# Five edits in a two-layer kernel of attention and mixture of experts on one core

## The chip, the cores and the metric

The kernel runs on one core of a Trainium2 chip, in one launch. The metric is device time in microseconds (us), the median of several runs. A core has five engines with queues of their own: TensorE (PE, with its weight loads shown apart as PEld), VectorE (DVE), ScalarE (ACT), GpSimd (POOL) and SyncE (SP), which here issues DMAs only. They run side by side and meet at semaphores. TensorE's clock has two levels, 1.2 and 2.4 GHz; the granted clock of a stretch is given as a share of the higher one. "fp32r" is a rounded 32-bit type for matmuls.

## What is computed

```python
x = x + 0.5 * _L0_ffn_ref(_layernorm(x), ...)      # 8 experts, 2 of them per token, and a shared one
x = x + _L0_attn_ref(_layernorm(x), ...)           # 16 heads, scores of a 2nd-order expansion of exp
x = x + 0.5 * _L0_ffn_ref(_layernorm(x), ...)      # the same weights again
x = x + 0.5 * _L1_ffn_ref(_layernorm(x), ...)      # 160 experts, 8 of them per token, and a shared one
x = x + _L1_attn_ref(_layernorm(x), ...)           # 8 heads, softmax, low-rank projections
x = x + 0.5 * _L1_ffn_ref(_layernorm(x), ...)
```

x is 16 batches of 256 tokens of 128 numbers, 32 tiles of 128 tokens in all. All of it is float32 within a tolerance.

## The kernel before

Everything of x stays in SBUF. Each engine runs a fixed list of instructions; the lists at the end of the source (sync, tensor, scalar, vector, gpsimd) call one function per stage, and the order inside a stage is written out by hand. The numbers of lines are those of the kernel before.

**First MoE** (twice, before and after the first attention). ln0_* normalise 32 tiles, turn them (L390) and multiply them by the router (L395). VectorE adds ScalarE's copies hnT_upper and hnT (L403, L404), GpSimd makes hnT_lower. router0_vector (L412) takes all 32 tiles at once: largest values (L421), picks (L425), a sigmoid on ScalarE (L446), normalised weights, their square root on ScalarE (L448), and a corrected root (L437 to L441). TensorE turns the weights (L463), ScalarE copies them (L453), SP stores them to the DRAM tensor roots (L470). experts0_sync then loads for each expert its weights (L498) and spreads its row of roots over all partitions (L503), three buffers deep. The experts run for two halves of 16 tiles; every matmul is three products of rounded upper and lower parts in fp32r (L514 to L516, L527 to L532).

**Attention of layer 0** (attn0_*). For each of 16 batches there are 8 steps, one per pair of heads. In step p TensorE makes the scores of the next pair (L1096, L1097) and weighs values with those of this pair (L1113); ScalarE squares scores (L1204) and takes sums (L1212), VectorE masks (L1302) and divides (L1316, L1320). Two pairs of results are turned together (turn_duo, L1121), copied (L1217), and after the last the output projection of the batch runs (L1148). In between, the list places work for later batches: turning their tokens (L1128), projections of queries and keys (L1135), values (L1141). Queries and keys are split into three bf16 parts (first_parts L1229, split_rest L1309, second_parts L1234, third on GpSimd L1292), which SP bounces through DRAM (L1279) and stacks by 12 DMAs into q_rows and k_rows (L1077); then SP issues a fill of zeros for the second MoE (L652). Scores of a batch wait for its stack.

**Second MoE** (groups_*, twice, each in two halves r of 16 tiles). GpSimd scatters token rows into DRAM by expert (L1049), groups of tiles are computed, stored, and GpSimd gathers 8 rows for each token, one indirect DMA per row and tile (L1061), into three buffers yr. combine (L988) on VectorE adds them with their gates into x by eight dependent instructions (L998). The sums of r = 1 stand in the first half of layer 1's attention, one at the end of each batch, and the last eight behind the router of r = 2. The sums of r = 0 and r = 2 stand between groups, those of r = 3 at the end.

## Time and profile before

| | us |
|---|---|
| median of 3 runs (2487.73 to 2492.45) | 2489.69 |
| the profiled execution | 2487.82 |
| its span, first to last instruction | 2485.8 |
| busy in the span: PE, DVE, ACT, POOL | 1617.4, 1544.5, 870.2, 1130.4 |
| mean granted TensorE clock | 0.809 |

Busy shares are means over stages with different limits. The chain that ended last is followed back through releasers, so its shares tell which engine sets the end in each stage. A row of a timeline has start, duration, engine, line, operation and tiles; the bracket at its end is idle time of that engine before it, and who ended that. Durations of matmuls hold a drained end that the next one overlaps; costs are better read from start to start.

### The profile page before, as it was taken

Reading aid. Unit: us, or ns where it says so; the run is one execution under the profiler, and the core shown is the slowest. Engines: PE = TensorE matmul, PEld = TensorE weight load, DVE = VectorE, ACT = ScalarE, POOL = GpSimd, SP = SyncE. Lnnn points to the kernel's source line nnn. Section 1 sums busy time; section 2 is a strip of 40 time slices with the busy share of each in tenths; the row PEclk is TensorE's granted clock in tenths of the full one; section 3 lists DMA queues with packets and bytes.
Section 4 is the critical chain, followed back from the end, with each engine's and each line's share of the span. In section 5 each row is a group of like instructions: output and inputs, shape, how many; then the busy total and the mean of one; then the engine's idle time right before and its main releaser. Section 6 shows DMA issues by size and latency. Waiting matters only on the chain.

```text
span 2485.8 us, 42729 instructions
## 1 busy us (share of the span) xinstructions
PE 1617.4 (65%) x12518; PEld 1311.2 (53%) x12518; DVE 1544.5 (62%) x5426; ACT 870.2 (35%) x1805; POOL 1130.4 (45%) x1159
## 2 busy tenths in 40 slices
PE   3886888888886874457767757750675776777100
PEld 3564777777775653346656645540454665666100
DVE  5464444445454779747767766773796677677333
ACT  2673455455434644112221217720682221212000
POOL 1341000000002337777646634417774773765576
PEclk9897899999986987678887868875898888878555
DMA  9854977777703622479989855401444997998321
GB/s 339 213 131 80 142 130 128 132 127 129 128 26 86 130 76 95 133 235 321 303 256 298 275 164 109 89 12 52 136 121 131 306 318 263 306 281 259 98 60 56
DMA packets 363822, 414.73 MB, mean 167 GB/s; under 512 B 49668, under 2 KB 298440, under 8 KB 363592
## 3 DMA queue, kind: packets, MB, share of 16 engines
q1 hardware_dynamic: 281576, 323.85, 49.5%
q0 software_dynamic: 32768, 67.17, 9.1%
q10 hardware_dynamic: 49248, 20.99, 3.4%
q8 instruction: 102, 1.67, 0.3%
q14 instruction: 128, 1.05, 0.2%
HBM read 237.49 MB, written 174.33 MB: 166 GB/s over the span
## 4 chain that ended last, share of the span: by engine, by line
PE 38%; DVE 23%; POOL 12%; issue 12%; ACT 5%; DMA 5%; SPq 3%; DVEq 2%; ACTq 1%; POOLq 0%
POOL yr L1061 6%; POOL slots_in L1049 5%; PE bank L924 5%; PE bank L912 5%; DVE x L998 4%; PE bank L1113 4%; PE bank L936 4%; DVE junk L788 2%; PE bank L1148 2%; PE bank L1141 2%; PE bank L1121 2%; DVE yg L1035 2%; DVE score L1018 2%; DVE score L1302 2%; DVEq L850 1%
## 5 line engine op out<-in xcount | busy, mean ns | idle before, releaser
L1061 POOL DMA_INDIRECT yr<-slots_out,row x512 | 485.1, 948 | 397.2 <-issue 146.4
L1049 POOL DMA_INDIRECT slots_in<-xn_all,into x512 | 499.3, 975 | 247.5 <-issue 175.0
L912 PE MATMUL bank<-ident,xg 128*128 128x128 f32 x1152 | 198.7, 329 | 229.1 <-DVE half_T L1011 142.5
L912 PEld LDWEIGHTS bank<-ident,xg 128*128 128x128 f32 x1152 | 157.6, 168 | 252.7 <-issue 212.2
L1302 DVE SCALAR_TENSOR_TENSOR score<-score,causal 128x384 f32<-128x384 f32 x256 | 140.7, 590 | 237.9 <-ACT score L1204 237.8
L998 DVE SCALAR_TENSOR_TENSOR x<-yr,gate,x 128x128 f32<-128x128 f32 x512 | 180.2, 352 | 161.6 <-DMA yr<-slots_out,row 145.8
L1035 DVE COPY yg<-bank 128x512 f32<-128x512 f32 x288 | 184.3, 682 | 153.6 <-PE bank L936 137.7
L959 ACT ACTIVATE half_T<-bank 128x512 f32<-128x512 f32 x144 | 86.0, 597 | 547.1 <-PE bank L912 365.8
L1292 POOL TENSOR_TENSOR qk_parts<-qk_rest,qk_parts 128x512 bf16<-128x512 f32 x32 | 36.3, 1156 | 428.6 <-ACT qk_parts L1234 428.6
L1113 PE MATMUL bank<-v,score 128*128 128x65 f32 x1536 | 205.7, 286 | 14.9 <-DVE y_tok L1320 9.3
L1113 PEld LDWEIGHTS bank<-v,score 128*128 128x128 f32 x1536 | 194.1, 203 | 23.9 <-DVE score L1302 10.9
L924 PE MATMUL bank<-half_T,score 128*64 128x128 f32 x2304 | 206.7, 337 | 0.0
L936 PE MATMUL bank<-wd,score 64*128 64x128 f32 x2304 | 189.9, 312 | 0.0
L924 PEld LDWEIGHTS bank<-half_T,score 128*64 128x64 f32 x2304 | 164.7, 172 | 32.2 <-issue 31.7
L936 PEld LDWEIGHTS bank<-wd,score 64*128 64x128 f32 x2304 | 161.9, 214 | 30.6 <-issue 30.6
L788 DVE SCALAR_TENSOR_TENSOR junk<-place,pick 128x160 f32<-128x160 f32 x512 | 164.5, 378 | 0.3 <-issue 0.3
L1018 DVE COPY score<-up_all 128x64 f32 x1152 | 140.0, 218 | 11.6 <-issue 11.2
L623 DVE SCALAR_TENSOR_TENSOR xn<-bank,spread 128x512 f32<-128x512 f32 x128 | 88.1, 690 | 86.1 <-DMA spread<-roots 39.4
L1204 ACT ACTIVATE score<-bank 128x384 f32<-128x384 f32 x256 | 111.4, 492 | 61.6 <-PE bank L1097 61.5
L1011 DVE COPY half_T<-bank 128x512 f32<-128x512 f32 x144 | 98.1, 681 | 55.3 <-PE bank L912 47.6
L1500 ACT ACTIVATE prob<-bank,least 128x256 f32<-128x256 f32 x256 | 109.4, 493 | 50.9 <-DVE least L1591 50.2
L1591 DVE TENSOR_REDUCE least<-bank 128x2 f32<-128x512 f32 x128 | 86.7, 684 | 49.4 <-PE bank L1388 49.1
(191 smaller groups left out, 3144.4 us busy)
## 6 DMA issues: line engine op xcount, KB each, us to landing
xg<-slots_in SPq DMA_DIRECT2D x144, 512.0 KB
slots_out<-yg SPq DMA_DIRECT2D x144, 512.0 KB
spread<-roots SPq DMA_DIRECT2D x32, 1024.0 KB, 8.6
slots_in<-fill SPq DMA_DIRECT2D x16, 1536.0 KB, 5.4
slots_in<-fill SPq DMA_DIRECT2D x6, 3072.0 KB, 26.6
wd<-in_moe_experts ACTq DMA_DIRECT2D x576, 32.0 KB
wd<-in_moe_experts SPq DMA_DIRECT2D x576, 32.0 KB
bounce<-qk_parts SPq DMA_DIRECT2D x32, 384.0 KB, 3.0
```

Of the source, the lines that this page charges most:

```text
L788: c.add(nc.vector.scalar_tensor_tensor(junk1[:, k % 4, :], place1[:, t, :], place8[:, half, at:at + 1], pick1[:, t, :], ALU.is_equal, ALU. ...
L912: last = nc.tensor.transpose(bank[j // QUAD][:, (j % QUAD) * P:(j % QUAD + 1) * P], xg[:, G % 4, j * D:(j + 1) * D], ident[:])
L924: last = nc.tensor.matmul(bank[2 + G % 2][e * INTER:(e + 1) * INTER, (j // 2) * P:(j // 2 + 1) * P], wu[:, G % 3, j, :], xgT[:, G % 2, j * ...
L936: last = nc.tensor.matmul(bank[4 + 2 * (G % 2) + e][:, (j // 2) * P:(j // 2 + 1) * P], hidT[rows, G % 2, (j // 2) * P:(j // 2 + 1) * P], w ...
L998: ins = nc.vector.scalar_tensor_tensor(xt, yr[:, R % 3, k, :], gate8[:, half, at:at + 1], xt, ALU.mult, ALU.add)
L1018: last = nc.vector.tensor_copy(wu[:, G % 3, tile, :], up_all[:, bass.ds(places[tile], INTER)])
L1035: nc.vector.tensor_copy(own[:, e], bank[4 + 2 * (G % 2) + e][:].rearrange("p (k d) -> p k d", d=D))\
L1049: nc.gpsimd.indirect_dma_start(slots_in, bass.IndirectOffsetOnAxis(into8[:, half, at:at + 1], 0), xn_all[:, own_tiles(r) + t, :], None).th ...
L1061: nc.gpsimd.indirect_dma_start(yr[:, R % 3, k, :], None, slots_out[half], bass.IndirectOffsetOnAxis(row8[:, half, at:at + 1], 0))\
L1113: last = nc.tensor.matmul(dst, w[:, at:at + P], v0[:, b % 2, j, h, :], start=(j == 0), stop=(j == i))
L1204: nc.scalar.activation(score0[:, h % RING0, :], scores[h % 2][:, 0:SEQ + P], ACT.Square, bias=1.0, scale=F0 ** -0.5).then_inc(s["squared"], 1)
L1302: nc.vector.scalar_tensor_tensor(w, w, 1.0, causal[:], ALU.add, ALU.mult).then_inc(s["masked"], 1)
```

## The change

1. In attention of layer 0 the turning of two pairs moves from steps 2, 4, 6 and 0 to 3, 5, 7 and 1; the output projection moves from step 1 to 2, the turning of tokens from 0 to 4, the projections from 3 to 6, the values from 4 to 7 to 1, 3, 4 and 5, and the steps of the other engines with them.
2. The projections and values of that attention use three products of rounded upper and lower parts in place of one float32 matmul. The weights' upper part is made on ScalarE and the lower part on VectorE once; the tokens' parts for each batch (hb_upper, hb_lower).
3. Gathered rows have nine buffers while r = 1 is gathered; of its 16 sums 12 stand in the first half of layer 1's attention, after the fourth head of each batch and the eighth of every other one.
4. combine becomes one product of all eight rows with their gates, one sum over them, and one addition.
5. The first MoE's router takes 16 tiles at a time. The experts of the first half begin after its own part; the second half's part follows on each engine's list, and SP stores it after the third spread. The first four experts' weights are loaded ahead of the first fills, and ahead of the router's stores the second time.

```diff
-            a0_wq, a0_wk = within("a0_wq", [P, H0 * F0]), within("a0_wk", [P, H0 * F0])
-            a0_wv = within("a0_wv", [P, H0 * E0])
+            a0_w = within("a0_w", [P, PROJ0])
...
+            a0_upper, a0_lower = within("a0_upper", [P, PROJ0], F32R), within("a0_lower", [P, PROJ0], F32R)
...
+            yr_more = at("yr_more", [P, MORE_ROWS, TOP, D])
...
-                        last = nc.tensor.matmul(bank[2][:, t * E8:(t + 1) * E8], hnT[:, t * P:(t + 1) * P], moe0_router[:],
-                                                start=True, stop=True)
-            last.then_inc(M0["logits"], 1)
+                        at = (t % HALF_TILES) * E8
+                        last = nc.tensor.matmul(bank[2 + t // HALF_TILES][:, at:at + E8], hnT[:, t * P:(t + 1) * P],
+                                                moe0_router[:], start=True, stop=True)
+                    if q % HQ == 0:
+                        last.then_inc(M0["logits"], 1)
...
+        def router0_vector(c, H):
+            half = H % HALVES
+            ts = slice(half * HALF_TILES, (half + 1) * HALF_TILES)
+            tiles = range(half * HALF_TILES, (half + 1) * HALF_TILES)
...
+        def router0_scalar(act, H):
...
+            act.wait_ge(M0["hnlower"], (H // HALVES + 1) * QUADS)
+            for k in range(HQ):
+                act.wait_ge(M0["wT"], H * HQ + k + 1)
+                q = half * HQ + k
+                nc.scalar.activation(hnT[0:E8, q * COLS:(q + 1) * COLS], bank[4 + k][0:E8, :], ACT.Copy)\
+                    .then_inc(M0["wTcopy"], 1)
...
+        def load_weights0(sp, N, e):
+            after(sp, M0["wlower"], N - SLOTS + 1)
+            sp.dma_start(raw[:, N % SLOTS, :], a["moe0_experts"][e]).then_inc(M0[f"load{N % SLOTS}"], 16)
...
+                if n % HALVES == 0 and e == SPREADS - 1:
+                    router0_sync(sp, n + 1)
...
+                if k < HQ and n % HALVES == 0:
+                    pe.wait_ge(M0["wTcopy"], (n + 1) * HQ + quad + 1)
...
+            if n % HALVES == 0:
+                router0_tensor(pe, n + 1)
...
+            u = t % (MORE_ROWS + 3) if r == 1 else t % 3
...
-            for k in range(TOP):
-                at = t * TOP + k
-                ins = nc.vector.scalar_tensor_tensor(xt, yr[:, R % 3, k, :], gate8[:, half, at:at + 1], xt, ALU.mult, ALU.add)
-                if k < TOP - 1:
-                    c.link(ins)
-            ins.then_inc(s["combined"], 1)
+            gates = gate8[:, half, t * TOP:(t + 1) * TOP].unsqueeze(2).broadcast_to([P, TOP, D])
+            c.link(nc.vector.tensor_tensor(rows, rows, gates, ALU.mult))
+            c.link(nc.vector.tensor_reduce(ysum[:, R % 2, :], rows.rearrange("p k d -> p d k"), AX, ALU.add))
+            nc.vector.tensor_tensor(xt, xt, ysum[:, R % 2, :], ALU.add).then_inc(s["combined"], 1)
...
+                products = ((a0_upper, hb_upper), (a0_upper, hb_lower), (a0_lower, hb_upper))
+                for n, (w, hb) in enumerate(products):
+                    last = nc.tensor.matmul(dst[:, g * SEQ:(g + 1) * SEQ], w[:, own], hb[:, nb % 2, :],
+                                            start=(n == 0), stop=(n == 2))
...
                     weigh(b, p)
-                    if p == 0 and b > b0:
+                    if p == 1 and b > b0:
                         turn_duo(b - 1, DUOS0 - 1)
-                    if p in (2, 4, 6):
+                    if p in (3, 5, 7):
                         turn_duo(b, p // 2 - 1)
...
+                    if p == 2 and b > b0:
                         pe.wait_ge(s["v"], 4 * b + 4)
+                        if b + 1 < b1:
+                            pe.wait_ge(s["rest"], 2 * b + 3)
                         output(b - 1)
...
+                    if b + 1 < b1 and p == 4:
                         if b > b0:
                             pe.wait_ge(s["added"], b)
+                        values(b + 1, 2)
...
+                    if b + 2 < b1 and p == 4:
+                        pe.wait_ge(s["v"], 4 * (b + 1) + 2)
+                        turn(b + 2)
+                    if b + 2 < b1 and p == 6:
+                        pe.wait_ge(s["v"], 4 * (b + 1) + 4)
                         project(b + 2)
...
+                    if b + 1 < b1 and p in (1, 3, 4, 5):
+                        copy_values(b + 1, (1, 3, 4, 5).index(p))
                     if b + 2 < b1:
-                        if p == 0:
+                        if p == 4:
                             copy_turned(b + 2)
-                        if p == 3:
+                        if p == 6:
                             first_parts(b + 2)
-                        if p == 4:
+                        if p == 7:
                             second_parts(b + 2)
...
+            def lower_tokens(nb):
+                dve.wait_ge(s["hb"], nb + 1)
+                nc.vector.tensor_tensor(hb_lower[:, nb % 2, :], right[:, 0:SEQ], hb_upper[:, nb % 2, :], ALU.subtract)\
+                    .then_inc(s["hblower"], 1)
...
+            c.link(nc.vector.tensor_tensor(a0_lower[:], a0_w[:], a0_upper[:], ALU.subtract))
...
-            attn1_vector(c, A1, 0, lambda k, h: combine(c, M1, 1, k) if h == H1 - 1 else None)
+            attn1_vector(c, A1, 0, lambda k, h: combine(c, M1, 1, 3 * k // 2 + h // QUAD) if h == 3 or (h == 7 and k % 2) else None)
...
-            for t in range(HALF_TILES // 2, HALF_TILES):
+            for t in range(3 * HALF_TILES // 4, HALF_TILES):
                 combine(c, M1, 1, t)
```

## Rows read from the trace of the kernel before

**Rows 1.** The chain in time (start us, us, what): output projections, attention of layer 0.
```profile
309.89 3.63 PE bank L1148 x32
...
678.39 3.63 PE bank L1148 x32
```
**Rows 2.** Timeline of TensorE (start us, us, engine, line, operation), one stretch of that attention.
```profile
439.74 1.50 PE L1113 MATMUL bank<-v,score 128*128 128x65 f32 x12
441.07 1.08 PE L1135 MATMUL bank<-hb_T,a_wq 128*128 128x256 f32 x4
...
442.86 0.27 PE L1096 MATMUL bank<-q_rows,k_rows 96*128 96x256 bf16 x1
...
443.19 1.50 PE L1113 MATMUL bank<-v,score 128*128 128x65 f32 x12
445.91 0.66 PE L1121 MATMUL bank<-ident,y_tok 128*128 128x128 f32 x4 [1.22 <-DVE y_tok L1320]
446.40 1.02 PE L1141 MATMUL bank<-a_wv,hb_T 128*128 128x512 f32 x2
447.26 0.27 PE L1096 MATMUL bank<-q_rows,k_rows 96*128 96x256 bf16 x1
```
**Rows 3.** Timeline of TensorE, rounded products of 512 columns in the first MoE.
```profile
89.61 0.39 PE L527 MATMUL bank<-h_parts,w_parts 128*128 128x512 f32 x1
89.84 0.39 PE L529 MATMUL bank<-h_parts,w_parts 128*128 128x512 f32 x1
```
**Rows 4.** Timeline of SP's queue, one batch; then DMA issues (count, size, us to landing).
```profile
448.99 1.47 SPq L1279 DMA_DIRECT2D bounce<-qk_parts  x2
...
469.11 0.38 SPq L652 DMA_DIRECT2D slots_in<-fill  x1
...
slots_in<-fill SPq DMA_DIRECT2D x2, 1536.0 KB, 6.4
```
**Rows 5.** Stretches of the first head (busy by engine, granted clock, DMA share, GB/s); SP's spread.
```profile
66.00:68.00 2.00, 1.70 (x11) 0.92 (x9) 0.00 (x0) 0.00 (x0) 0.00 (x0) 1.00 0.76 246
68.00:70.00 2.00, 0.00 (x0) 0.00 (x0) 0.00 (x0) 1.27 (x3) 0.00 (x0) 1.00 0.05 10
...
72.94 0.44 SPq L503 DMA_DIRECT2D spread<-roots  x1
```
**Rows 6.** Timeline of the second head of the first MoE, several engines.
```profile
760.62 0.42 DVE L418 COPY logit<-bank 128x256 f32<-128x256 f32 x1 [6.87 <-PE bank L395]
...
774.65 6.46 PE L463 MATMUL bank<-ident,gate 128*8 128x128 f32 x32 [14.14 <-DVE gate L441]
...
783.80 0.43 SPq L503 DMA_DIRECT2D spread<-roots  x1
...
792.45 0.69 DVE L623 SCALAR_TENSOR_TENSOR xn<-bank,spread 128x512 f32<-128x512 f32 x1 [17.85 <-DMA spread<-roots]
```
**Rows 7.** Timeline: GpSimd's gather and VectorE's first and last sum after router r = 2.
```profile
1677.51 0.94 POOL L1061 DMA_INDIRECT yr<-slots_out,row  x1 [48.89 <-DVE x L998]
...
1674.19 3.05 DVE L998 SCALAR_TENSOR_TENSOR x<-yr,gate,x 128x128 f32<-128x128 f32 x8
...
1729.39 3.07 DVE L998 SCALAR_TENSOR_TENSOR x<-yr,gate,x 128x128 f32<-128x128 f32 x8 [6.78 <-DMA yr<-slots_out,row]
```
**Rows 8.** Stretches: eight batches of each half of layer 1's attention.
```profile
1493.00:1622.00 129.00, 94.58 (x733) 66.17 (x731) 91.64 (x228) 93.96 (x227) 61.17 (x65) 0.88 0.48 95
1757.00:1875.00 118.00, 84.39 (x730) 59.74 (x730) 109.30 (x432) 92.85 (x227) 87.57 (x91) 0.96 0.41 118
```
**Rows 9.** Groups of VectorE by form (count | busy us, mean ns | idle us).
```profile
L1634 DVE TENSOR_TENSOR qk_parts<-qk_rest,qk_parts 128x512 bf16<-128x512 f32 x16 | 11.1, 696 | 1.5
L799 DVE TENSOR_TENSOR gate<-gate,gsum 128x128 f32<-128x128 f32 x4 | 1.2, 292 | 0.1
L339 DVE TENSOR_TENSOR lnt<-bst 128x16 f32<-128x16 f32 x6 | 1.1, 184 | 0.2
L339 DVE TENSOR_TENSOR lnt<-bst 128x32 f32<-128x32 f32 x3 | 0.6, 212 | 0.1
```

More of the change, by code:

```diff
@@ L47 @@
 SP_TILES = 4
+MORE_ROWS = 6
 H0, F0, E0 = 16, 16, 64
@@ L455, in wT_bank @@
-        def wT_bank(q):
-            return bank[(0, 1, 6, 7)[q % 4]]
-        def router0_tensor(pe, stage):
-            pe.wait_ge(M0["weights"], stage + 1)
-            for q in range(QUADS):
-                after(pe, M0["wTcopy"], stage * QUADS + q - 3)
+            c.eng.wait_ge(M0["sigmoid"], H + 1)
+            g, r, l = gate0[:, ts, :], root0[:, ts, :], logit0[:, ts, :]
+            c.link(nc.vector.scalar_tensor_tensor(g, pick0[:, ts, 0:E8], PICKED, g, ALU.is_equal, ALU.mult))
+            c.link(nc.vector.tensor_reduce(wsum[:, ts], g, AX, ALU.add))
@@ L462, in router0_tensor @@
+        def router0_tensor(pe, H):
+            half = H % HALVES
+            pe.wait_ge(M0["weights"], H + 1)
+            for k in range(HQ):
+                if half:
+                    pe.wait_ge(M0["wTcopy"], (H - 1) * HQ + k + 1)
                 for j in range(QUAD):
-                    last = nc.tensor.transpose(wT_bank(q)[0:E8, j * P:(j + 1) * P], gate0[:, q * QUAD + j, :], ident[:])
+                    last = nc.tensor.transpose(bank[4 + k][0:E8, j * P:(j + 1) * P],
+                                               gate0[:, half * HALF_TILES + k * QUAD + j, :], ident[:])
```

215 lines of the change are left out of this document (119 added, 96 removed).

## The prediction

> **What bounds the kernel now.** I read the chain of waits first, as a list in time, because the averages of the page hide its stages: attention of layer 0, for instance, keeps TensorE at nine tenths and VectorE at five, while the last stage leaves TensorE empty. Then, stage by stage, I read the timeline of the engine that the chain names and the idle time noted in front of its instructions. Four places matter for this change. In attention of layer 0 the output projection of successive batches stands 30.71 us apart (13 rows, 12 gaps) [rows 1], and TensorE is the engine that is rarely free; what idle it has stands in front of the turning of pairs [rows 2]. At the head of each first MoE the experts wait for routed weights that come through DRAM [rows 5, 6]. Between the two halves of layer 1's attention VectorE waits for gathered rows [rows 7]. And the sums over gathered rows themselves run on VectorE.
>
> The profiled execution took 2487.82 us (span 2485.8, 2.0 around it). The median of the runs shown is 2489.69, 1.87 above it. I sum against 2487.82 and add 1.87 at the end.
>
> **Attention, layer 0: turning later.** TensorE's cost of a step with one pair is read from starts of the timeline [rows 2]: scores 0.33 (442.86 to 443.19), weighing 1.33 (439.74 to 441.07), turning two pairs 0.49 (445.91 to 446.40), values 0.86 (446.40 to 447.26), both projections 1.79 (441.07 to 442.86); the output takes 3.63 [rows 1]; turning two token tiles is half a turning of pairs, 0.25. Today a turning follows the weighing at once and needs the pair before it divided; VectorE divides only after masking the scores just made. From the end of those scores (443.19) to the turning (445.91) that is 2.72, of which weighing covers 1.33: TensorE is idle. Four of eight steps pay it. The sum over steps 0 to 7 is 3.79, 5.29, 3.54, 3.45, 4.40, 2.52, 4.40, 2.52 = 29.9, against 30.71 read; the missing 0.8 I call lower clock and small waits, and keep.
>
> In the changed order the turning stands one step later, where the division is a step old. A product in rounded parts costs 0.23 for 512 columns, from the first MoE's matmuls at full clock, one after the other [rows 3]; values then take three, 0.69, and both projections twelve of 256 columns, 1.38 if half the columns cost half (no row shows 256; the other end is 0.23 each, 2.76). Extras per step are 0, 1.18, 3.63, 1.18, 0.94, 1.18, 1.38, 0.49 = 9.98; with 8 x 1.66 = 13.28 that is 23.3. A weighing still needs 2.72 behind its scores, so steps with extras under 1.06 wait: step 0 by 1.06, step 7 by 0.57, step 4 by 0.12, 25.0 in all. The copies of first and second parts on ScalarE move to steps 6 and 7, between squares that are now due sooner; I add 0.5, and the 0.8 from above: **26.3** a batch.
>
> Something else is late next. SP's round per batch is bounce, then the twelve stacking DMAs, then the fill: from the bounce's issue to the stack's landing 20.1 (448.99 to 469.11), then the fill, 6.4 to landing [rows 4]. Laid end to end that is 26.5, and the next bounce is issued behind the fill on SP's queue. So the period cannot fall much under 26.5 unless fill and bounce overlap; I take **26.4**, a gain of 4.3 over 15 batches, 65. The head pays: ScalarE's upper part of the weights is covered by the layer norm, but VectorE's lower part of 1536 columns (1.8 by 1.05 ns a column, [rows 9]) and the lower part of the tokens, 256 columns (0.43), stand before the first projection, about 2.5. Net **-62**. Ends: -41 with the dear projections (period 27.8), -83 if fill and bounce hide (25.0). The other moved steps (normalising, values spread over steps 1 to 5, an add's wait before the third values) find their inputs a step old; at nothing they are covered by the 3.6 of output at step 2, and cost up to 0.4 a batch if not.
>
> **First MoE's router by halves.** At the first head, the DMA engines are full of the first fills until about 67.5 (246 GB/s, then 10) [rows 5], and the routed weights' stores queue behind them, whenever they are issued. The four early weight loads go ahead of the fills and push them back by 0.5 MB, 1.3. So the first spread goes out at about 70.2 instead of 72.94 [rows 5]: **-3**, at most -5, at least 0. At the second head nothing else moves. From logits to the end of VectorE's part it is 14.0 (760.62 to 774.65), and from there to the spread's issue 9.2 (to 783.80) [rows 6]. VectorE sits idle 6.9 before the logits; half of them are there then, but ScalarE's sigmoid stands behind its copies of the last tiles, so the first half starts its tail some 2 us before 760.62 at best. Half the tiles take about 6 off the 14.0 (table loads and small fixed steps stay) and 3 off the 9.2. With the weights already in, the spread has DMA to itself: 8.65 (783.80 to 792.45) shrinks by about 1.5. I take 13 of these: **-13**, ends -8 and -16. The second half's routing (half of VectorE's 14.0 and of TensorE's 6.5 [rows 6], and as much again in waits of ScalarE) lies in the wait for the first spread and costs nothing while the spread takes its 8.65. SP is moved too: after the third spread it waits for the second half's stores before it loads the fifth expert's weights; three spreads stand ahead of it by then, so it costs nothing unless the second half is late, and up to 6 a head if it is.
>
> **Nine buffers.** GpSimd stops for VectorE's sums in three buffers, and stands 48.9 us until the first sum after the router [rows 7]. The eight sums left at that point run from 1674.19 to 1732.46 (1729.39 and 3.07), five of them waiting about 6.8 for their rows; with statistics behind the last, which I put at 0.3, that is 58.6 us. With nine buffers, gathering goes on through the first half of attention; twelve sums are placed there, four are left with all rows present: 4 x 3.35 (3.05 and the 0.3) = 13.4, so -45. The four that move into attention cost there. Eight batches took 129.0 with one sum each in a lump, and 118.0 in the second half, where VectorE has more to do (109.3 against 91.6) in small pieces [rows 8]: a lump holds up the minima that follow. I charge the whole lump, 4 x 3.1 = 12; ends 8 and 16. Net **-33**, ends -24 and -40.
>
> **Sums over heads** (of the eight gathered rows). Today 3.05 for eight dependent instructions [rows 7]. After: a product of 1024 columns, 0.70 for 512 plus 512 x 1.05 ns = 1.23 (the 1.05 from 0.292 at 128 and 0.696 at 512) [rows 9], a sum of 1024 columns, an addition 0.29, two gaps of 0.04. No row shows a sum over a strided view. At the plain rate it is 1.22, and all 2.82. Reading every sixth word costs 28 ns for 16 columns, 1.75 a column [rows 9]; at that rate it is 1.94, and all 3.54. I take the mean, 3.18, +0.1 a sum; 44 of the 64 stand where VectorE is on the chain or nearly so: **+4**, ends -10 and +22.
>
> What the rows show of strided reads bears on a rule. In the Trainium skill, "Advanced Engine Details and Errata", section SBUF Cachelines, a read that meets a new line each time is said to be slower; by that rule the strided sum is the dear one, and the sum below would be -89 rather than -107. The trace agrees as far as its strided rows go: 1.75 against 1.05.
>
> **Sum.** -62 - 3 - 13 - 33 + 4 = -107; 2487.8 - 107 = 2380.8, plus 1.87: **2382**. The last stage, gathers one after the other on GpSimd, is as before.
>
> **Rivals.** (A) DMA takes over in attention: if the fill delays the bounce, and the bounce the stack, the period is the 26.5 laid end to end and about 2 of waits of SP between them, 28.5. For it: the round is already 26.5 of 30.7. Against it: today a fill has landed by 475.5 and the next bounce goes out some 4 later, so the queue is empty for a while. The gain there falls to 33 - 2.5 = 31: **2413**. (B) The strided sum is dear: +22 instead of +4, **2400**. For it: the strided row. Against it: that row has two strided inputs, the sum only one. (C) The halves do not do what they say, since the first spread is held by the second half's work on VectorE, ScalarE or SP, which today has no second half: -16 falls away, **2398**. (D) Slower than before: rounded products cost what full ones do. Then values take 12 x 0.86 and projections 12 x 0.45 in place of 12 x 0.23 and 12 x 0.115, 11.6 a batch more than in my sum; the period is 38, attention loses 15 x 7.3 + 2.5 = 112, and the rest gives 45: **2557**. It turns to a loss where attention's period passes 33.5, that is at about six tenths of that price. The spacing of 0.23 speaks against it.
>
> **How the numbers follow.** Forecast 0.60; A 0.14; B 0.15; C 0.08; D 0.03. Forecast, with its unknown costs, spans 2345 to 2415; A, B and C end below 2430. The range 2340 to 2430 leaves out D and the tails, about 0.15. Differences under 0.2% can't be told from none here. Faster 0.95 (all but D and half of a stray case), same 0.02, slower 0.03.
>
> **What would show it.** The output rows of attention 26 to 27 us apart, no idle before the turnings but some before weighings of steps 0 and 7, perhaps a wait for the stacked rows before a batch's first score; a rounded product of 256 columns every 0.115; the second head's spread issued some 13 us sooner after the logits; GpSimd without a stop of 49 us; four sums after the third router within 14 us; a strided sum between 1.2 and 1.95. Wrong it would be most of all by a period of attention that stays above 29.

## The result, and the profile after

| | before | after |
|---|---|---|
| median, us | 2489.69 | 2418.08 (2416.72 to 2426.56, 3 runs) |
| ratio after / before, 95% interval | | 0.974 (0.9709 to 0.977) |
| the profiled execution, us | 2487.82 | 2426.56 (span 2424.6) |
| busy: PE, DVE, ACT, POOL, us | 1617.4, 1544.5, 870.2, 1130.4 | 1615.3, 1600.4, 879.9, 1149.2 |
| mean granted TensorE clock | 0.809 | 0.799 |

By the medians the change gained 71.6 us, two thirds of the 107 forecast (65 by the ratio); the time lies inside the range. The sum hides that its terms came out very differently. By stages of the two profiled executions, each read from the first or last instruction of its kind on the timelines (they add up to 61, since the profiled execution of the changed kernel is the longest of its three):

| stage | before | after | difference | forecast |
|---|---|---|---|---|
| start to the end of the first MoE's second half | 202.7 | 201.8 | -0.9 | -3 |
| attention of layer 0, to the first turning behind it | 537.2 | 520.8 | -16.4 | -62 |
| from there to the end of the next first half of experts | 111.7 | 96.2 | -15.5 | -13 |
| second MoE to the last group of r = 1 | 611.6 | 615.3 | +3.7 | |
| first half of layer 1's attention, to the router of r = 2 | 164.3 | 164.0 | -0.3 | +12 |
| that router and the sums behind it, to the first scores of the second half | 127.3 | 81.5 | -45.8 | -45 |
| second half, router and groups, to the last group | 555.8 | 569.1 | +13.3 | |
| last gathers and sums | 175.2 | 175.9 | +0.7 | |

The sums over heads had +4 in the forecast, spread over the fourth, fifth, seventh and last row. The largest miss is attention.

**Attention.** The chain in time shows the output projections of the changed kernel (start, us, what); they answer to [rows 1].

```profile
280.87 3.63 PE bank L1201 x32
...
663.31 3.63 PE bank L1201 x32
```

There are 13 gaps between these two: 29.42 a batch, against 30.71 before and 26.4 forecast. The timeline of one batch shows where the 3 us are; it answers to [rows 2]. First TensorE alone, then the seam between two batches on four engines (start, us, engine, line, operation, idle time before it and who ended that).

```profile
464.34 0.48 PE L1193 MATMUL bank<-a_upper,hb_upper 128*128 128x512 f32 x1
464.67 0.40 PE L1193 MATMUL bank<-a_upper,hb_lower 128*128 128x512 f32 x1
464.90 0.40 PE L1193 MATMUL bank<-a_lower,hb_upper 128*128 128x512 f32 x1
465.14 0.28 PE L1143 MATMUL bank<-q_rows,k_rows 96*128 96x256 bf16 x1
...
472.26 0.37 PE L1185 MATMUL bank<-hb_upper,a_upper 128*128 128x256 f32 x1
...
473.78 0.28 PE L1143 MATMUL bank<-q_rows,k_rows 96*128 96x256 bf16 x1
...
476.60 1.14 ACT L1293 ACTIVATE qk_parts<-qk_rest 128x512 bf16<-128x512 f32 x2
477.63 0.86 ACT L1263 ACTIVATE score<-bank 128x384 f32<-128x384 f32 x2
...
476.93 1.52 PE L1160 MATMUL bank<-v,score 128*128 128x65 f32 x12 [0.54 <-DVE y_tok L1380]
478.29 0.27 PE L1143 MATMUL bank<-q_rows,k_rows 96*128 96x256 bf16 x1
...
477.29 2.58 POOL L1352 TENSOR_TENSOR qk_parts<-qk_rest,qk_parts 128x512 bf16<-128x512 f32 x2 [25.51 <-ACT qk_parts L1293]
...
478.15 2.14 DVE L1362 SCALAR_TENSOR_TENSOR score<-score,causal 128x384 f32<-128x384 f32 x2 [1.36 <-ACT score L1263]
480.41 0.42 DVE L1380 TENSOR_TENSOR y_tok<-bank,rec 128x256 f32<-128x256 f32 x1
...
480.98 2.79 PE L1160 MATMUL bank<-v,score 128*128 128x65 f32 x12 [2.10 <-DVE y_tok L1380]
483.57 1.06 PE L1168 MATMUL bank<-ident,y_tok 128*128 128x128 f32 x4
```

The rounded products keep their price: values take 0.80 (464.34 to 465.14), the first of three 0.33 and the others 0.23; twelve projections take 1.52 (472.26 to 473.78). No idle time is left in front of turnings. But at the seam ScalarE makes its second parts first and the two squares (0.86) behind them; GpSimd's third parts run from 477.29 to 479.87, and VectorE's two masks, 1.03 elsewhere, take 2.14 in that time. The division stands behind them, and the second weighing of the batch behind that: TensorE waits 2.10, in every batch. Then everything on TensorE takes longer: the weighing 2.79 where it takes 1.50, the turning 1.06 where it takes 0.66 [rows 2]. The stretches of another batch show why (busy time of PE, PEld, DVE, ACT, POOL, then the granted clock, DMA share, GB/s):

```profile
281.00:295.00 14.00, 14.00 (x121) 13.03 (x119) 7.21 (x20) 7.65 (x19) 0.00 (x0) 1.00 0.96 151
295.00:303.00 8.00, 5.42 (x49) 4.75 (x47) 5.92 (x12) 5.65 (x13) 2.58 (x2) 1.00 0.33 108
303.00:311.00 8.00, 7.96 (x36) 7.25 (x37) 3.39 (x10) 2.27 (x6) 0.00 (x0) 0.52 0.96 132
```

The pauses lie in the second stretch. Behind them the granted clock is 0.52: in the third stretch TensorE is busy all the time, and nearly all of it at 1.2 GHz, the lower level.

**The sums.** One line of each instruction, with its shortest, median and longest duration (ns), first and last start:

```profile
L1044 DVE TENSOR_TENSOR yr<-yr,gate x54: 1205/1218/1260, 1256.3 to 2418.3; 128x1024 f32<-128x1024 f32 x54
...
L1045 DVE TENSOR_REDUCE ysum<-yr x54: 1870/1872/1966, 1257.6 to 2419.6; 128x128 f32<-128x1024 f32 x54
```

The strided sum takes 1.87, near the dear end of the forecast (1.94). The whole takes 3.44 (1644.35 to 1647.79 below) against 3.05 for the eight instructions of [rows 7].

**Nine buffers.** The sums behind the router of r = 2, first and last, on VectorE; they answer to [rows 7]:

```profile
1644.35 1.22 DVE L1044 TENSOR_TENSOR yr_more<-yr_more,gate 128x1024 f32<-128x1024 f32 x1
1645.60 1.87 DVE L1045 TENSOR_REDUCE ysum<-yr_more 128x128 f32<-128x1024 f32 x1
1647.50 0.29 DVE L1046 TENSOR_TENSOR x<-x,ysum 128x128 f32<-128x128 f32 x1
...
1658.55 0.29 DVE L1046 TENSOR_TENSOR x<-x,ysum 128x128 f32<-128x128 f32 x1
```

Four sums in 14.5, none waiting for rows, where eight took 58.3 (1674.19 to 1732.46).

**The second head** of the first MoE, SP and VectorE, answers to [rows 6]:

```profile
748.58 2.77 SPq L489 DMA_DIRECT2D roots<-hnT  x4
752.66 3.42 SPq L530 DMA_DIRECT2D spread<-roots  x3
758.74 3.75 SPq L489 DMA_DIRECT2D roots<-hnT  x4
760.85 1.29 DVE L656 SCALAR_TENSOR_TENSOR xn<-bank,spread 128x512 f32<-128x512 f32 x2 [3.76 <-DMA spread<-roots]
```

From the first turning of the stage (722.6, before 739.9) to the first use of a spread it is 38.3, before 52.6 (792.45 less 739.9). The second half's stores go out at 758.74, behind three spreads, and hold up nobody.

### The profile page after: what moved, and what is told of

Its sections match the earlier page's. It is cut to its first block, busy times and chain, and to the rows that moved or that the text cites. A ratio compares the mean times of both kernels' runs of the same rounds, so it can differ in the third digit from the quotient of the medians.

```text
span 2424.6 us, 42680 instructions
## 1 busy us (share of the span) xinstructions
PE 1615.3 (67%) x12646; PEld 1342.0 (55%) x12646; DVE 1600.4 (66%) x5151; ACT 879.9 (36%) x1814; POOL 1149.2 (47%) x1159
## 3 DMA queue, kind: packets, MB, share of 16 engines
q14 instruction: 125, 1.02, 0.2%
## 4 chain that ended last, share of the span: by engine, by line
PE 43%; DVE 23%; POOL 11%; issue 9%; DMA 5%; ACT 4%; SPq 2%; DVEq 2%; ACTq 1%; POOLq 0%
PE bank L1160 8%; POOL slots_in L1094 5%; PE bank L970 5%; POOL yr L1108 5%; PE bank L958 5%; PE bank L982 4%; DVE ysum L1045 3%; DVE junk L834 3%; PE bank L1201 3%; PE bank L1193 2%; DVE score L1063 2%; DVE yg L1080 2%; DVEq L896 2%; DVE yr L1044 2%; PE bank L1168 1%
## 5 line engine op out<-in xcount | busy, mean ns | idle before, releaser
L1108 POOL DMA_INDIRECT yr<-slots_out,row x432 | 420.8, 974 | 280.6 <-issue 124.5
L958 PE MATMUL bank<-ident,xg 128*128 128x128 f32 x1152 | 197.9, 328 | 241.2 <-DVE half_T L1056 166.0
L1362 DVE SCALAR_TENSOR_TENSOR score<-score,causal 128x384 f32<-128x384 f32 x256 | 146.8, 615 | 219.0 <-ACT score L1263 219.0
L1160 PE MATMUL bank<-v,score 128*128 128x65 f32 x1536 | 223.3, 302 | 39.5 <-DVE y_tok L1380 39.2
L1160 PEld LDWEIGHTS bank<-v,score 128*128 128x128 f32 x1536 | 211.1, 218 | 48.2 <-DVE score L1362 35.0
L1044 DVE TENSOR_TENSOR yr<-yr,gate 128x1024 f32<-128x1024 f32 x54 | 66.0, 1222 | 108.4 <-DMA yr<-slots_out,row 108.4
L1056 DVE COPY half_T<-bank 128x512 f32<-128x512 f32 x144 | 98.5, 684 | 52.6 <-PE bank L958 50.6
L1010 ACT ACTIVATE score<-bank 128x512 f32<-128x512 f32 x144 | 85.7, 595 | 88.6 <-PE bank L970 82.6
## 6 DMA issues: line engine op xcount, KB each, us to landing
slots_in<-fill SPq DMA_DIRECT2D x6, 3072.0 KB, 26.4
```

Source lines behind the costliest of these rows:

```text
L958: last = nc.tensor.transpose(bank[j // QUAD][:, (j % QUAD) * P:(j % QUAD + 1) * P], xg[:, G % 4, j * D:(j + 1) * D], ident[:])
L1044: c.link(nc.vector.tensor_tensor(rows, rows, gates, ALU.mult))
L1108: nc.gpsimd.indirect_dma_start(gathered_rows(u)[:, k, :], None, slots_out[half], bass.IndirectOffsetOnAxis(row8[:, half, at:at + 1], 0))\
L1160: last = nc.tensor.matmul(dst, w[:, at:at + P], v0[:, b % 2, j, h, :], start=(j == 0), stop=(j == i))
L1362: nc.vector.scalar_tensor_tensor(w, w, 1.0, causal[:], ALU.add, ALU.mult).then_inc(s["masked"], 1)
```

## The experiments

Each was run beside the kernel before, whose median on that chip was 2485.19 (the changed kernel again, squares first, the pause filled, eight instructions), 2483.16 (strided write, queries' stack first, float32, late weights) or 2482.57 (the other four).

**The changed kernel again.**

> The changed kernel once more, unaltered, so that the edits below are compared on one chip, and to see how far its times scatter (2416.7 to 2426.6 so far, the profiled execution being the longest). Every theory expects 2418 +-6, with attention's output projections 29.4 us apart, a wait of 2.1 us in front of the second weighing of each batch, and the last sums ending about 176 us after the last group.

2424.58, ratio 0.975 (0.9733 to 0.9767). Its runs lie between 2420 and 2432, so single profiles of one kernel differ by some 10 us. Most of that is attention of layer 0: the same code, with the pause at the seam, took 508 to 521 from the end of the first MoE to the first turning behind it, in the profiles of the six runs here that have it.

**Squares first.**

```diff
                     for h in (2 * p + 2, 2 * p + 3):
...
+                    if p == 0 and b0 < b and b + 1 < b1:
+                        second_parts(b + 1)
                     sums(b, p)
...
-                        if p == 7:
-                            second_parts(b + 2)
```

> In attention of layer 0 ScalarE makes the second parts of queries and keys one step later, behind the two squares of the next batch's step 0 instead of ahead of them; GpSimd's third parts and the bounce follow some 0.9 us later. Theory 1 (a collision at the seam of two batches: the second parts hold up the squares, and GpSimd's third parts overlap VectorE's masks, which take 2.14 for two instead of 1.03): the masks of that step are back at 1.03, the wait of 2.10 in front of the second weighing shrinks to about the 1.06 of the forecast, and the period falls from 29.4 to 28.3 if TensorE's clock still drops there, or to about 25 if it doesn't; times 15 batches that is 2402 or 2352. Rival (the round over DRAM, bounce, stack and fill, sets the period): the wait only moves to the first scores of a batch, which then wait for stacked rows, and the time stays at 2418 or rises by up to 14 (0.9 for each of 15 batches).

2381.18, 43 less than the changed kernel; ratio 0.9565 (0.9525 to 0.9605). One seam, TensorE and VectorE, and the next first scores of another batch:

```profile
366.38 0.28 PE L1143 MATMUL bank<-q_rows,k_rows 96*128 96x256 bf16 x1 [1.76 <-DMA k_rows<-bounce]
...
397.79 1.52 PE L1160 MATMUL bank<-v,score 128*128 128x65 f32 x12 [0.53 <-DVE y_tok L1380]
...
399.69 1.52 PE L1160 MATMUL bank<-v,score 128*128 128x65 f32 x12
...
400.04 2.03 DVE L1362 SCALAR_TENSOR_TENSOR score<-score,causal 128x384 f32<-128x384 f32 x2 [0.49 <-ACT score L1263]
```

The second weighing waits for nothing here (it starts 1.9 behind the first, before the edit 4.05). The overlap isn't gone, it has moved: masks of a later step take 2.03, behind which values and the output stand. Theory 1 holds, by more than it promised (a wait of 1.06 was expected). Part of the rival comes in second: first scores of most batches now wait for stacked rows, 0.2 to 2.9, and the mean of 15 periods is 26.4.

**The pause filled.**

```diff
                     weigh(b, p)
+                    if p == 0 and b + 1 < b1:
+                        pe.wait_ge(s["rest"], 2 * (b + 1) + 2)
+                        pe.wait_ge(s["v"], 4 * b + 4)
+                        for n in range(8):
+                            nc.tensor.matmul(right[:], hb_upper[:, (b + 1) % 2, 0:P], a0_upper[:, 0:512], start=True, stop=True)
```

> Eight rounded products of 512 columns whose result nobody reads stand between the first and the second weighing of each batch of attention of layer 0, where TensorE is idle for 2.1 us; they take 8 x 0.23 = 1.9. Nothing else is changed, so the second weighing starts no earlier. Theory 2 (the idle time itself lets TensorE's clock fall to its lower level, and the work behind it, 7.4 us where it would be 4.2 at the higher level, costs 3.2 a batch): the clock stays at the higher level, the period falls from 29.4 to about 26.2, and the time to about 2418 - 15 x 3.2 = 2370. Rival (the clock falls for another reason, such as how busy the engine was before): the granted clock falls as before, and the time is 2418, or a little more because of the work added. Rival of the round over DRAM: the clock stays up, but the time saved turns into a wait for stacked rows, and the period stays above 28.

2378.24, 46 less; ratio 0.9569 (0.9532 to 0.9607). Two batches, same columns as above:

```profile
300.00:326.50 26.50, 25.66 (x213) 23.37 (x211) 16.20 (x41) 15.71 (x38) 2.60 (x2) 1.00 0.84 150
326.50:353.00 26.50, 25.67 (x213) 23.34 (x211) 16.16 (x41) 15.69 (x38) 2.60 (x2) 1.00 0.86 149
```

Work that nobody needs makes the kernel faster. The second weighing starts as late as ever behind the first (4.07), but the clock stays at 1.00, and the period is 26.5, batch after batch. So of the 29.4, 2.9 are the lower clock, and it no longer falls once this idle time is filled.

**Eight instructions for the sums.**

```diff
-            c.link(nc.vector.tensor_tensor(rows, rows, gates, ALU.mult))
-            c.link(nc.vector.tensor_reduce(ysum[:, R % 2, :], rows.rearrange("p k d -> p d k"), AX, ALU.add))
-            nc.vector.tensor_tensor(xt, xt, ysum[:, R % 2, :], ALU.add).then_inc(s["combined"], 1)
+            for k in range(TOP):
+                at = t * TOP + k
+                ins = nc.vector.scalar_tensor_tensor(xt, rows[:, k, :], gate8[:, half, at:at + 1], xt, ALU.mult, ALU.add)
...
```

> The sum over eight gathered rows is again eight dependent instructions (3.05 us), in the changed kernel with its nine buffers and all else. By the trace the product, the strided sum and the addition take 1.22, 1.87 and 0.29, with gaps 3.46. Theory (the dear end of the forecast held, and the sums on the chain pay it): 2 x 16 sums between groups x 0.4 = 13, the four before the second half of attention 1.6, the last 0.4; the time falls by 15, to 2403. Rival (other engines hide the sums): it stays within 4 of 2418. The opposite, that eight dependent instructions cost more on the chain than the sum of their rows: the time rises.

2395.27, 29 less, twice what was expected; ratio 0.9643 (0.9622 to 0.9665). By stages against the changed kernel of the same call: groups with sums take 196.5 and 195.3 against 205.8 and 205.5, and the first half of layer 1's attention with its router 156.8 against 164.9; the sums behind that router 1.5 less. That is 29.1. The groups of r = 3, changed kernel, then this one:

```profile
2075.00:2250.00 175.00, 122.01 (x1150) 104.33 (x1152) 132.64 (x379) 33.42 (x58) 104.56 (x107) 0.78 0.82 260
```

```profile
2040.00:2205.00 165.00, 117.85 (x1152) 99.86 (x1154) 123.86 (x450) 33.33 (x58) 100.62 (x106) 0.80 0.88 277
```

A sum costs 0.6 a group (9.7 over 16 sums), where its own instructions are 0.4 longer. The granted clock is 0.78 against 0.80 beside it; how the remaining 0.2 divides between clock and order stays open.

**Strided write in place of strided read.**

```diff
-MORE_ROWS = 6
+MORE_ROWS = 5
...
+        prod = sb("prod", [P, D, TOP])
...
-            c.link(nc.vector.tensor_tensor(rows, rows, gates, ALU.mult))
-            c.link(nc.vector.tensor_reduce(ysum[:, R % 2, :], rows.rearrange("p k d -> p d k"), AX, ALU.add))
+            c.link(nc.vector.tensor_tensor(prod[:].rearrange("p d k -> p k d"), rows, gates, ALU.mult))
+            c.link(nc.vector.tensor_reduce(ysum[:, R % 2, :], prod[:], AX, ALU.add))
```

> On top of the changed kernel: the product of the eight gathered rows with their gates is written with the eight rows side by side for each column (a strided write into a tile of its own), and the sum reads it without stride. The room for the tile comes from one buffer of gathered rows, eight in place of nine. Theory 1 (the stride of the read is what makes the sum dear, and a strided write costs no more than a plain one): the sum takes 1.22 in place of 1.87, the product stays at 1.22, a whole sum 2.8; the time falls below that with eight instructions, 2424 - 29 - 5 = 2390. Theory 2 (a stride costs the same either way): the sum takes 1.22, the product 1.87, the time stays at 2424. Rival (summing eight neighbours is dear in itself): the sum stays at 1.87 without a stride.

2433.00, 8 more than the changed kernel on another chip; ratio 0.9784 (0.9743 to 0.9826), which overlaps with that kernel's.

```profile
L1045 DVE TENSOR_TENSOR prod<-yr,gate x54: 1982/1999/2046, 1249.5 to 2425.5; 128x1024 f32<-128x1024 f32 x54
...
L1046 DVE TENSOR_REDUCE ysum<-prod x64: 1219/1220/1221, 1251.5 to 2427.5; 128x128 f32<-128x1024 f32 x64
```

Theory 2, with a product dearer than its 1.87: the sum alone is as cheap as a product (1.22), and the stride costs 0.65 where it is read and 0.78 where it is written. The last gathers and sums take 185.0, against 175.7 in the changed kernel run again, and the trace shows where the 9 come from, one gather on GpSimd and the next:

```profile
2331.27 1.51 POOL L1109 DMA_INDIRECT yr<-slots_out,row  x1 [0.31 <-issue]
...
2333.09 0.94 POOL L1109 DMA_INDIRECT yr<-slots_out,row  x1 [0.30 <-issue]
```

The first was issued while the product with the strided write ran (2330.10 to 2332.10). Of the 128 gathers of that stage 15 take 1.46 to 1.72, 9.1 more in all than at 0.94. In the changed kernel, beside the product without a stride, none is longer than 1.02.

**Queries' stack first**, on top of squares first.

```diff
-                sp.wait_ge(s["bounced"], 32 * nb + 32)
-                stack(sp, bounce, (q_rows, k_rows), H0, nb % 2, s["stacked"])
+                for c, done in enumerate(("qbounced", "bounced")):
+                    sp.wait_ge(s[done], 16 * nb + 16)
+                    stack(sp, bounce[c:c + 1], ((q_rows, k_rows)[c],), H0, nb % 2, s["stacked"], c)
...
```

> On top of the run with the squares first: the six stacking DMAs of the queries are issued as soon as the bounce of the queries has landed, instead of after both bounces; nothing else. In that run (2381) the first scores of most batches waited 0.2 to 2.9 us for stacked rows, and in three batches TensorE's clock fell behind such a wait (periods of 30 to 32 among ones of 24.6 to 26.3). Theory (with the seam mended, the round over DRAM is what comes next): the stack lands about 1.4 earlier (the distance of the two bounces), most of those waits vanish, the long batches with them, the period comes to about 25, and the time to 2381 - 15 x 1.3 = 2362. Rival (the stack is limited by what the DMA engines move, not by its start): the landing stays, and the time is 2381 +-5.

2357.55; ratio 0.9487 (0.9447 to 0.9528). Output projections of two successive batches:

```profile
298.00 3.79 PE L1201 MATMUL bank<-a_wo,y_T 128*128 128x128 f32 x32
...
322.57 3.79 PE L1201 MATMUL bank<-a_wo,y_T 128*128 128x128 f32 x32
```

24.57 apart, and 24.9 in the mean of 12, with the granted clock at 1.00 from 272 to 613; some first scores still wait for rows, 0.2 to 1.9. The theory holds: with the seam mended, the way over DRAM came next.

**float32 products**, on top of the pause filled.

```diff
-                for n, (hb, w) in enumerate(((hb_upper, a0_upper), (hb_lower, a0_upper), (hb_upper, a0_lower))):
-                    last = nc.tensor.matmul((right, left)[c][:], hb[:, nb % 2, jt * P:(jt + 1) * P], w[:, own],
-                                            start=(n == 0), stop=(n == 2))
+                nc.tensor.matmul((right, left)[c][:], hb_T[:, nb % 2, jt * P:(jt + 1) * P], a0_w[:, own], start=True, stop=True)
...
```

> On top of the run with the pause filled (period 26.5, clock at its higher level throughout): projections and values of attention of layer 0 are single float32 matmuls again, and the pause is filled with two float32 products (2 x 0.86 = 1.7) instead of eight rounded ones. The conversions go: no lower parts on VectorE. Theory (TensorE bounds each batch at 26.5, and a rounded product costs 0.233 for 512 columns and 0.12 for 256, as the trace of the changed kernel shows): a batch grows by 4 x (0.86 - 0.80) for values, whose first product takes 0.32, and by 1.79 - 1.52 for projections, 0.5 in all; period 27.0, time 2378 + 8 = 2386. By the forecast's prices it would be 4 x 0.17 + 0.41 = 1.1, 2394. Rival (the rounded parts carry most of attention's gain): period 30, time over 2420.

2391.57; ratio 0.9608 (0.9559 to 0.9657). The clock stays at 1.00 and the period is 27.37 in 12 batches in a row, 0.85 more than with rounded parts, between the 0.5 expected and the 1.1 by the forecast's prices; 15 x 0.85 = 12.8, and 13.3 lie between the medians (9.7 by the ratios). That is all that the rounded parts are worth, about an eighth of what the next experiment gives for the later turning.

**Turning sooner**, on top of the queries' stack first.

```diff
-                    if p == 1 and b > b0:
+                    if p == 0 and b > b0:
                         turn_duo(b - 1, DUOS0 - 1)
-                    if p in (3, 5, 7):
+                    if p in (2, 4, 6):
                         turn_duo(b, p // 2 - 1)
...
```

> On top of the run with the queries' stack first (2357.6, period 25): pairs are turned where the kernel before turned them, right behind the weighing whose pair before must first be divided; all other moves stay. Theory (the forecast: each of these four turnings waits about 1.2 for the division, and part of what it costs is already waited elsewhere): 3 to 5 a batch, and more where TensorE's clock falls behind the waits; period 28 to 31, time 2357.6 + 45 to 90. Rival (the later turning only moves the wait to the next weighing): period 25 to 26, time under 2375.

2461.24, 104 more; ratio 0.9912 (0.9895 to 0.9929). The waits of part of a batch, and the stretch of the whole:

```profile
357.36 0.66 PE L1168 MATMUL bank<-ident,y_tok 128*128 128x128 f32 x4 [0.75 <-DVE y_tok L1383]
364.04 0.66 PE L1168 MATMUL bank<-ident,y_tok 128*128 128x128 f32 x4 [0.75 <-DVE y_tok L1383]
369.15 2.43 PE L1160 MATMUL bank<-v,score 128*128 128x65 f32 x12 [1.00 <-DVE y_tok L1383]
```

```profile
348.00:381.00 33.00, 30.39 (x205) 27.59 (x204) 14.98 (x40) 15.52 (x37) 2.58 (x2) 0.81 0.76 123
```

The period is 32.6 (mean of 12), 7.7 more and beyond the 28 to 31 expected. The waits come to 2.5 a batch, two in front of turnings and one in front of a weighing, where the theory had 3 to 5 in front of four turnings; the other 5 or so go with a clock of 0.81 where it was 1.00. In the mended kernel the later turning is thus worth more than any other part of the change, and two thirds of that by way of the clock. With it undone attention takes 564.1 in all, more than the 537.2 of the kernel before.

**Third parts wait**, on the changed kernel.

```diff
                     pool.wait_ge(s["second"], 2 * nb + c + 1)
+                    if nb > b0 + 1:
+                        pool.wait_ge(s["masked"], (nb - 1) * H0 + 4)
```

> On top of the changed kernel: GpSimd holds its third parts back until VectorE has masked the first four heads of the next batch; ScalarE's order is unaltered, so the squares still stand behind the second parts. Theory 1a (the overlap of the two engines is what lengthens the masks, and half of the wait): the two masks of the seam take 1.03 in place of 2.14, the wait in front of the second weighing falls from 2.10 to 1.0, and if the clock then stays up the period falls to 26 or 27 (the bounce starts 1.9 later, so some scores wait for stacked rows), the time to 2424 - 40 = 2384; if the clock still falls, 2424 - 15 = 2409. Theory 1b (the late squares alone make the wait): the masks stay at 2.14 or the wait stays at 2, and the time is 2424 or more.

2401.39, 23 less; ratio 0.9667 (0.9643 to 0.969).

```profile
411.53 1.03 DVE L1364 SCALAR_TENSOR_TENSOR score<-score,causal 128x384 f32<-128x384 f32 x2 [1.36 <-ACT score L1263]
...
413.02 2.68 DVE L1364 SCALAR_TENSOR_TENSOR score<-score,causal 128x384 f32<-128x384 f32 x2
...
413.25 2.02 PE L1160 MATMUL bank<-v,score 128*128 128x65 f32 x12 [0.98 <-DVE y_tok L1382]
...
412.70 2.58 POOL L1354 TENSOR_TENSOR qk_parts<-qk_rest,qk_parts 128x512 bf16<-128x512 f32 x2 [28.05 <-DVE score L1364]
```

Theory 1a: without the overlap the masks of the seam are at 1.03 and the wait at 0.98, half of the 2.10; the next masks, which now meet GpSimd, take 2.68. The time lies between the two that were named, since the clock still falls in many batches (27.9 a batch, clock 0.87 from 330 to 420).

**Late weights**, on the changed kernel.

```diff
-                if n % HALVES or e >= SLOTS:
-                    load_weights0(sp, N, e)
+                load_weights0(sp, N, e)
...
-            load_first_weights0(sp, 0)
-            load_first_weights0(sp, 2)
```

> On top of the changed kernel: the first four experts' weights of each first MoE are loaded between the spreads again, behind the router's stores, instead of ahead of them. The router stays in halves. Theory (the halves shorten the head, the early weights only free DMA for the first spread): the second head grows by 1 to 3 of the 15.5 it gained, the first by up to 1; time 2424 + 3. Rival (the early weights carry the gain): the second head grows by 10 or more, and the time is 2434 or above.

2425.01, within 1 us of the changed kernel; ratio 0.9757 (0.9716 to 0.9798). The second head and its experts take 100.0 against 96.5, a little more than the 1 to 3 expected, so 3.5 of the 15.5 come from the early weights and 12 from the halves. The first head doesn't grow (200.5 against 201.2). In the whole time the 3.5 is lost in attention's scatter.

**Three buffers**, on top of eight instructions for the sums.

```diff
-            u = t % (MORE_ROWS + 3) if r == 1 else t % 3
+            u = t % 3
...
-            for t in range(3 * HALF_TILES // 4, HALF_TILES):
+            for t in range(HALF_TILES // 2, HALF_TILES):
                 combine(c, M1, 1, t)
```

(and one sum at the end of each batch again).

> On top of the changed kernel with eight instructions for the sums (2395): gathered rows have three buffers again, and the sums stand where they stood in the kernel before, eight in the first half of layer 1's attention and eight behind the third router. Theory (stage times of that run against the kernel before: 13.0 against 58.3 for the sums behind the router, and 156.8 against 164.3 from the last group to that router): 45 and 8 come back, 2395 + 53 = 2448. The forecast's sum (45 less 12 for four more sums in attention): 2428. Rival (the gathers would have been hidden anyway): under 2410.

2448.97, 54 more; ratio 0.9862 (0.9827 to 0.9897). Of the eight sums behind the router, the first that waits and the last:

```profile
1646.67 3.08 DVE L1045 SCALAR_TENSOR_TENSOR x<-yr,gate,x 128x128 f32<-128x128 f32 x8 [4.83 <-DMA yr<-slots_out,row]
...
1686.94 3.07 DVE L1045 SCALAR_TENSOR_TENSOR x<-yr,gate,x 128x128 f32<-128x128 f32 x8 [6.58 <-DMA yr<-slots_out,row]
```

From that router's first turning to the scores of the second half it is 125.5 against 78.6, and the half before it 162.2 against 156.8: 47 and 5. The forecast's charge of 12 for the sums in attention had the wrong sign: VectorE's waits for scores in front of its minima come to 37.6 in that half with one sum at the end of each batch, and to 9.6 with twelve after fourth and eighth heads. Places and buffers were changed together, so which of them did it isn't separated.

**Together**: squares first, queries' stack first, eight instructions.

> The three edits that gained time, together on the changed kernel: squares first, the queries' stack first, eight dependent instructions for the sums. Theory (they lie in different stages, so they add): 2357.6 - 29.3 = 2328. Rival (what attention gains is lost later): not below 2345.

2336.61, between the theory's 2328 and the rival's 2345; ratio 0.9408 (0.9389 to 0.9427), against 0.974 for the change as it was. In attention the outputs stand 24.6 apart in nine batches of 12. Of the 29 for the sums 21 arrived here. In the profile the rows where sums stand are 19 shorter than in the run with the queries' stack first (groups with sums 7.2 and 7.4, first half of layer 1's attention 4.4). The same groups, with the same three instructions for a sum, take 201.5 to 206.1 from run to run, and 195.3 to 197.9 with eight, so 29 and 21 can't be told apart.

## Why the forecast held, and where it didn't

**Attention, later turning: the mechanism was right, the seam was mis-sized.** The step that failed stands in these words: "so steps with extras under 1.06 wait: step 0 by 1.06", and behind it "I add 0.5, and the 0.8 from above". Step 0's wait was 2.10. The change put the second parts ahead of the squares, and with them GpSimd's third parts beside the masks. I had charged the moved copies and had left out the queue that they are passed on to. With the squares first step 0 waits for nothing, or for 0.6 where the first scores came late. The 1.06 was too long even then: the wait in front of the first weighing (0.57 in the forecast, 0.53 measured) lies behind step 0's scores already, and the forecast added the two. That the mended kernel runs at 24.6 in most batches, near the forecast's 25.0, is in part luck: the forecast had 23.3 of work and 1.75 of waits, while the batch shown above has 23.9 and 0.6. The trace of before shows the same overlap where those steps stood then, two masks of 1.82 beside third parts, and I hadn't read these rows (timeline of GpSimd and VectorE):

```profile
447.79 2.28 POOL L1292 TENSOR_TENSOR qk_parts<-qk_rest,qk_parts 128x512 bf16<-128x512 f32 x2 [28.03 <-ACT qk_parts L1234]
...
449.13 1.82 DVE L1302 SCALAR_TENSOR_TENSOR score<-score,causal 128x384 f32<-128x384 f32 x2 [3.28 <-ACT score L1204]
```

The 0.8 for lower clock was kept as a constant, while with the longer pause the clock cost 2.9. 24.6, 1.9 for the pause (26.5 with the pause filled) and 2.9 for the clock are the 29.4.

On the overlap the Trainium skill, "SBUF — State Buffer", section "Who interferes with whom", says that a VectorE instruction with two inputs from SBUF and a GpSimd instruction that reads SBUF hold each other up. The masks and the third parts are such a pair, and the trace agrees: two masks take 2.14, 2.03 and 2.68 where they meet third parts and 1.03 where they don't.

**Rounded products.** "if half the columns cost half" nearly held: 0.12 for 256 columns, 12 in 1.52 against 1.38. Rival D is out. Their worth was 0.85 a batch.

**"Something else is late next."** It wasn't in the changed kernel: there the stack had landed at 498.57, and the first score that needs it ran at 503.43. As soon as the seam was mended first scores did wait for stacked rows, at 26.4 a batch, but not by the round that the forecast and rival A laid end to end. From the run with squares first, the first scores, GpSimd's first third part and the next bounce:

```profile
420.27 0.28 PE L1143 MATMUL bank<-q_rows,k_rows 96*128 96x256 bf16 x1 [0.89 <-DMA k_rows<-bounce]
...
424.55 1.16 POOL L1352 TENSOR_TENSOR qk_parts<-qk_rest,qk_parts 128x512 bf16<-128x512 f32 x1 [23.36 <-ACT qk_parts L1293]
...
425.74 0.38 SPq L1339 DMA_DIRECT2D bounce<-qk_parts  x1
```

The bounce goes out 0.03 behind the third part (425.71), and so it does in every batch but the second, in the kernel before as well: it doesn't wait for the fill, so rival A's first link is missing. The round is 20 from the bounce to the landing of the stack, and 5.5 from there through the first scores, squares, second and third parts to the next bounce. "the next bounce is issued behind the fill on SP's queue" was true of the order, but it is not what the bounce waits for, and a sum near the right length was luck. Queries stacked sooner shortened this round and took most of the waits out.

**Heads.** Second head: -13 forecast, -15.5 measured, 12 of it by the halves; rival C is out. First head: -3 forecast, -0.9 measured. The spread went out at 72.04, not at 70.2. "push them back by 0.5 MB, 1.3" failed: with the early weights ahead of the fills the DMA engines are full until 70 (407 GB/s, then 68), and with late weights until about 68 (303, then 23), where the spread went out at 69.83. The early weights cost the fills some 2 to 3, and so most of what they were to bring.

**Nine buffers.** "so -45" came out as -45.8. "I charge the whole lump, 4 x 3.1 = 12" failed: with eight instructions for a sum the half took 156.8, 7.5 less than before, with 12 sums instead of 8. The charge rested on the difference of two halves [rows 8], which differ in more than the lump. One experiment gives the whole part 54, against 33.

**Sums over heads.** "I take the mean, 3.18" failed: the strided sum is at the dear end, 1.87, and a sum at 3.44 to 3.46. The price on the chain was 29, more than rival B's 22, since the groups pay 0.6 a sum and attention pays too. Rival B therefore happened. The rule cited ahead, "Advanced Engine Details and Errata", section SBUF Cachelines of the Trainium skill, is borne out: 1.87 against 1.22 for a sum of as many columns with and without the stride.

So 46 too much for attention was partly made up by 21 too little for the buffers, while the sums cost 25 more: 57 are left of the 107, near the 61 between the two profiles. The range held because it was wide enough for such a case, and not because its terms were right.

## What to carry to other kernels

When a step moves, follow it through every engine that it is handed on to, and look which instructions then run beside each other, not only which wait for each other: here a copy moved on ScalarE slowed VectorE by way of GpSimd. A pause on TensorE can be paid twice, here 1.9 a batch as idle time and 2.9 as the slower clock behind it, so a pause that can't be closed may be worth filling. Three instructions in place of eight were no gain here, since one of the three reads or writes with a stride.

## What the runs showed of the hardware that was not expected

- Eight products that nobody reads, in a pause of some 2 us, took 46 us off the kernel: the clock stayed at 2.4 GHz in attention, where it fell to 1.2 in every batch before.
- Waits of 0.75 to 1.00, three in a batch, went with a granted clock of 0.81, while the kernel before, with waits of up to 1.22 in front of its turnings, ran at 0.94 to 1.00, and the run with the queries' stack first, with waits of up to 1.31, at 1.00 from 272 to 613. What TensorE did beside the waits differs, and the runs don't separate it.
- On VectorE 1024 columns take 1.22 in a row, 0.65 more when read 128 apart, and 0.78 more when written 8 apart.
- A gather on GpSimd takes 1.5 in place of 0.94 when it is issued beside the product with the strided write, and 0.94 beside the plain one.
